# Reordering the opening of a two-layer attention and expert kernel

### Which function is being tuned?

```python
q = einsum('nle,fe->nlf', layernorm(x), Wq); k, v = (einsum('nle,fe->nlf', ctx, W) for W in (Wk, Wv))   # 16 heads of 16
attn = einsum('nhqd,nhkd->nhqk', q, k) / sqrt(16)
attn = where(padding_mask[:, None, :, None], attn, -inf)
attn = where(attention_mask[:, None], attn, -inf)
x = x + softmax(attn) @ v @ Wo + bo
...
src = layernorm(x)
q, k, v = src @ Wq + bq, src @ Wk + bk, src @ Wv + bv          # second layer's own weights
x1 = layernorm(src + (softmax(q k / 4) @ v) @ Wo + bo)         # times ln1_g, plus ln1_b
e = floor(x1 @ router_w + router_b) mod 4
x = x + layernorm(x1 + relu(x1 @ W1[e] + b1[e]) @ W2[e] + b2[e])
```

### What does the change do?

The opening is reordered. On SyncE the first batch's mask is loaded by itself ahead of the second batch's context, the rest of the masks later; the k parts of block 0 are loaded back before its q parts are stored; the small constants, the weights 7 and bias_qk are loaded later, the last two in block 1. On TensorE block 1's context and k come before block 0's v, twelve fillers ahead of the loop instead of 24, and two units of maxima instead of three ahead of the first scores; unit 0 then computes two heads of maxima at each head of scores. VectorE takes over the split of block 1's k from GpSimd. The rows without a key are computed in blocks 1, 3 and 5, some batches at a time, and the bias fold is in block 2, in another bank.

```diff
         s_w0 = {o: sem(f"first_w_{o}_loaded") for o in "qkv"}
-        s_masks_in = sem("masks_loaded")
+        s_mask0, s_masks_in = sem("first_mask_loaded"), sem("masks_loaded")
         s_ident = sem("ident_bf_ready")
...
         V = {n: vec[:, i, :] for i, n in enumerate(VECS)}
-        N_EARLY, N_LATE = 3 + 2 * 8, 6
+        N_EARLY, N_LATE, N_SECOND = 2 + 8, 6, 3 + 8 + 1
         block = ctx.enter_context(nc.Block())
...
-            def load_stacks(n, half):
+            def load_k_stack(n, half):
...
                                  k_dram[n, p0:p0 + k, :, hs, :].rearrange("r d h k -> (r d) h k")).then_inc(s_stack[n % 2][half], 16)
+            def load_q_stack(n, half):
+                hs = slice(8 * half, 8 * half + 8)
                 sp.wait_ge(s_stored[n % 2]["q"], 16 * (n // 2 + 1))
...
+            def load_stacks(n, half):
+                load_k_stack(n, half)
+                load_q_stack(n, half)
             def store_x1(m):
...
+            mask_rows = m_d.rearrange("(n p) e -> p n e", p=P)
             load_ctx(0)
...
             load_w(0, s_w0["q"])
+            sp.dma_start(mask_u8[:, 0:TT, :], mask_rows[:, 0:TT, :]).then_inc(s_mask0, 16)
+            load_ctx(1)
             load_w(2, s_w0["v"])
-            load_ctx(1)
             load_x(1)
-            sp.dma_start(mask_u8, m_d.rearrange("(n p) e -> p n e", p=P)).then_inc(s_masks_in, 16)
             store_parts(0, "k")
+            load_k_stack(0, 0)
             store_parts(0, "q")
-            load_stacks(0, 0)
-            load_stacks(0, 1)
+            load_q_stack(0, 0)
+            load_k_stack(0, 1)
+            load_q_stack(0, 1)
+            store_parts(1, "k")
+            sp.dma_start(mask_u8[:, TT:TILES, :], mask_rows[:, TT:TILES, :]).then_inc(s_masks_in, 16)
+            load_k_stack(1, 0)
             load_x(2)
             load_ctx(2)
-            store_parts(1, "k")
             store_parts(1, "q")
-            load_stacks(1, 0)
-            sp.dma_start(pad_sb[:, :], io["pad"]).then_inc(s_early, 16)
-            load_vec(0, 3, s_early)
+            load_q_stack(1, 0)
             for c in range(NB):
...
                 if c == 0:
+                    sp.dma_start(pad_sb[:, :], io["pad"]).then_inc(s_early, 16)
+                    load_vec(0, 3, s_early)
                     load_x(3)
-                    load_wo(7, s_early)
                     load_wo(3, s_early)
-                    sp.dma_start(bias_qk[:, :, :], io["bias_qk"]).then_inc(s_early, 16)
                 if c + 4 < NB and BLOCKS[c + 4][0] == 0:
...
                         load_w(n, s_w1in)
+                    sp.dma_start(bias_qk[:, :, :], io["bias_qk"]).then_inc(s_w1in, 16)
+                    load_wo(7, s_w1in)
                 if c == 2:
...
             def bank_six_left(n):
-                if n in (1, 2):
+                if n >= 1:
                     pe.wait_ge(s_full["k"], n)
-                if n == 3:
-                    pe.wait_ge(s_bvw, 1)
-                if n >= 4:
-                    pe.wait_ge(s_full["k"], n)
+                if n == 5:
+                    pe.wait_ge(s_bo1, 1)
...
                         pe.wait_ge(s_x1, n - 2)
-                    if n == 2:
-                        pe.wait_ge(s_bo1, 1)
                     if n == 0:
...
                         pe.wait_ge(s_x1, m)
+                    else:
+                        pe.wait_ge(s_early, 16 * N_EARLY)
                 last = half_project(b_seven, 4 * a + 3, o_t, t)
...
                 pe.wait_ge(s_bvr, 1)
-                pe.wait_ge(s_full["k"], 3)
+                pe.wait_ge(s_full["k"], 5)
                 for c in range(KC):
...
                 pe.wait_ge(s_bvw, 1)
-                pe.wait_ge(s_early, 16 * N_EARLY)
-                pe.wait_ge(s_full["q"], 3)
                 for c in range(KC):
-                    last = mm(b_seven[:, 0:E], bv_wide[:, c, :], w_attn[:, 7, c, :], start=(c == 0), stop=(c == KC - 1))
+                    last = mm(b_six[:, E:2 * E], bv_wide[:, c, :], w_attn[:, 7, c, :], start=(c == 0), stop=(c == KC - 1))
                 last.then_inc(s_bvo, 1)
...
             pe.wait_ge(s_ident_in, 16)
-            for n in range(2):
-                turn_ctx(n)
-                keep_busy(2)
-                for t in range(KC):
-                    project_k(n, t)
-                keep_busy(4 - 2 * n)
-                turn_input(n)
-                keep_busy(2)
-                for t in range(KC):
-                    project_q(n, t)
-                keep_busy(2)
-                for t in range(TT):
-                    project_v(n, t)
-            keep_busy(24)
+            turn_ctx(0)
+            keep_busy(2)
+            for t in range(KC):
+                project_k(0, t)
+            keep_busy(4)
+            turn_input(0)
+            keep_busy(2)
+            for t in range(KC):
+                project_q(0, t)
+            turn_ctx(1)
+            keep_busy(2)
+            for t in range(KC):
+                project_k(1, t)
+            for t in range(TT):
+                project_v(0, t)
+            turn_input(1)
+            keep_busy(2)
+            for t in range(KC):
+                project_q(1, t)
+            keep_busy(2)
+            for t in range(TT):
+                project_v(1, t)
+            keep_busy(12)
...
             pe.wait_ge(s_ones, 3)
-            for U in range(AHEAD):
+            for U in range(AHEAD - 1):
                 for i in range(GH):
...
                         keep_busy(2)
-                if U < 2:
-                    turn_max(U)
+                turn_max(U)
             pe.wait_ge(s_bias, 1)
...
                     U = GROUPS * c + g
+                    if c == 1 and s == 0:
+                        pe.wait_ge(s_bias, 2)
                     scores(U, i)
-                    if U + AHEAD < UNITS:
+                    if U == 0:
+                        for N in range(8 + 2 * i, 10 + 2 * i):
+                            max_scores(N // GH, N % GH)
+                        if i == 1:
+                            turn_max(2)
+                    elif U + AHEAD < UNITS:
                         max_scores(U + AHEAD, i)
-                    if i == 0 and U + 2 < UNITS:
+                    if i == 0 and U >= 1 and U + 2 < UNITS:
                         turn_max(U + 2)
...
                         if n == 4 and s == 0:
-                            pe.wait_ge(s_w1in, 16 * 3)
+                            pe.wait_ge(s_w1in, 16 * N_SECOND)
                         if s == 0 and BLOCKS[n][0] == 0:
                             turn_ctx(n)
-                        if s == 1 - BLOCKS[n][0]:
+                        if s == (3 if c == 0 else 1 - BLOCKS[n][0]):
                             turn_input(n)
...
                             project_k(n, s - 2)
-                        if s in (4, 5):
-                            project_q(n, s - 4)
+                        if s - (c == 0) in (4, 5):
+                            project_q(n, s - (c == 0) - 4)
                         if s in (13, 14):
                             project_v(n, s - 13)
-                    if c == 0:
-                        if s == 7:
+                    if c == 2:
+                        if s == 11:
                             turn_bias_v()
-                        if s == 9:
+                        if s == 13:
                             project_bias_v()
...
             take(0, "q")
-            take_v(0)
             copy_ctx(1)
             take(1, "k")
+            take_v(0)
             copy_input(1)
...
                     nc.scalar.activation(probs[:, U % 2, i, :], b_score[i % 2][:, :], ACT.Exp).then_inc(s_exp, 1)
-                    if i == 0 and U + 2 < UNITS:
+                    if i == (U == 0) and U + 2 < UNITS:
                         copy_max(U + 2)
-                    if i == 1 and U + 2 < UNITS:
+                    if i == 1 + (U == 0) and U + 2 < UNITS:
                         shift_row(U + 2)
...
                             copy_ctx(n)
-                        if s == 2 - BLOCKS[n][0]:
+                        if s == (3 if c == 0 else 2 - BLOCKS[n][0]):
                             copy_input(n)
...
                             if n == place(1, 0):
-                                act.wait_ge(s_early, 16 * N_EARLY)
+                                act.wait_ge(s_w1in, 16 * N_SECOND)
                                 act.wait_ge(s_scaled, 1)
                             take(n, "k")
-                        if s == 6:
+                        if s == (7 if c == 0 else 6):
                             take(n, "q")
...
             inverse_root(in_norm, 1)
-            split(1, "k")
             split(1, "q")
...
-            def split_first(o):
+            def split(n, o):
                 k = OPS[o]
-                hi, mid, lo = (parts[:, 0, k, r, :, :] for r in range(3))
-                dve.wait_ge(s_full[o], 1)
+                hi, mid, lo = (parts[:, n % 2, k, r, :, :] for r in range(3))
```

(63 more changed lines are left out.)

### Where does the old version spend its time?

How to read it: one execution, slowest core, us unless ns; L and a number is a source line. 1 busy time by engine, 2 the same in 40 slices (tenths; PEclk the granted TensorE clock), 3 DMA queues, 4 the chain that set the end, 5 groups by cost and what they waited for, 6 DMA issues and landing times.

```text
span 644.9 us, 12598 instructions
## 1 busy us (share of the span) xinstructions
PE 555.9 (86%) x3952; PEld 375.8 (58%) x3955; DVE 402.8 (62%) x1271; ACT 251.4 (39%) x506; POOL 275.2 (43%) x342
## 2 busy tenths in 40 slices
PE   7975699999999999899999997973179999999990
PEld 4643476776676666566666664441137776666670
DVE  6372666676776876776766767755715555555562
ACT  2212255565665565465655565450011111111110
POOL 6404113514525635524535444033034666666652
PEclk8968599999999999999999999886579999999996
DMA  6636355644556555455555435470011112111210
GB/s 175 148 117 154 88 127 139 201 134 129 145 134 168 164 143 134 145 146 144 139 120 158 119 102 166 119 279 33 1 41 41 62 52 62 34 49 55 62 49 15
DMA packets 60467, 72.39 MB, mean 112 GB/s; under 512 B 9465, under 2 KB 50813, under 8 KB 60161
## 3 DMA queue, kind: packets, MB, share of 16 engines
q1 hardware_dynamic: 55744, 63.22, 35.2%
q0 software_dynamic: 3648, 8.40, 4.2%
q10 hardware_dynamic: 1024, 0.13, 0.1%
HBM read 53.90 MB, written 19.27 MB: 113 GB/s over the span
## 4 chain that ended last, share of the span: by engine, by line
PE 51%; DVE 13%; issue 10%; DMA 10%; POOL 8%; SPq 5%; ACT 1%; POOLq 0%; DVEq 0%; ACTq 0%
PE bank L672 9%; PE bank L690 8%; PE bank L553 6%; PE bank L419 6%; PE bank L413 6%; PE bank L535 5%; PE bank L515 4%; DMA stack<-q_parts 3%; PE bank L539 3%; DMA q_parts<-parts 3%; SPq L312 2%; DMA k_parts<-parts 2%; PE bank L681 2%; DVE junk_max L1064 2%; SPq L284 2%
## 5 line engine op out<-in xcount | busy, mean ns | idle before, releaser
L801 ACT ACTIVATE probs<-bank 128x512 f32<-128x512 f32 x256 | 150.7, 596 | 145.9 <-PE bank L539 93.5
L1064 DVE CUSTOM_DVE_ANT_0 junk_max<-bank,bias_all 128x256 bf16<-128x256 f32 x256 | 96.1, 419 | 69.4 <-PE bank L515 69.1
L1067 DVE TENSOR_REDUCE rowmax<-bank 128x2 bf16<-128x512 f32 x128 | 86.2, 685 | 54.3 <-PE bank L515 53.6
L535 PE MATMUL bank<-stack 97*128 97x256 bf16 x512 | 116.4, 281 | 1.6 <-ACT probs L801 1.4
L515 PE MATMUL bank<-stack 96*128 96x256 bf16 x512 | 101.8, 282 | 11.8 <-DMA stack<-q_parts 8.3
L672 PE MATMUL bank<-w,o_t 128*128 x152 | 71.9, 617 | 0.8 <-ACT o_t L828 0.6
L553 PE MATMUL bank<-probs,v_ones 128*32 128x256 f32 x1024 | 70.4, 394 | 2.0 <-ACT probs L801 2.0
L413 PE MATMUL bank<-w,w_attn 128*128 128x256 f32 x256 | 70.6, 402 | 0.8 <-ACT w L718 0.5
L848 POOL TENSOR_TENSOR rstd_output<-var_eps_output,neg_half 128x2 f32<-128x2 f32 x35 | 25.1, 717 | 104.5 <-DVE var_eps_output L1028 103.8
L690 PE MATMUL bank<-w,stack 128*128 x304 | 68.8, 380 | 0.4 <-ACT stack L833 0.4
L690 PEld LDWEIGHTS bank<-w,stack 128*128 128x128 f32 x304 | 57.7, 190 | 16.1 <-issue 9.3
(11 more groups left out here) (150 smaller groups left out, 785.7 us busy)
## 6 DMA issues: line engine op xcount, KB each, us to landing
w<-in_w SPq DMA_DIRECT2D x16, 512.0 KB, 8.1
k_parts<-parts SPq DMA_DIRECT2D x16, 384.0 KB, 4.2
q_parts<-parts SPq DMA_DIRECT2D x16, 384.0 KB, 3.2
stack<-k_parts SPq DMA_DIRECT2D x32, 192.0 KB
stack<-q_parts SPq DMA_DIRECT2D x32, 192.0 KB
stack<-k_parts SPq DMA_DIRECT2D x32, 128.0 KB
stack<-q_parts SPq DMA_DIRECT2D x32, 128.0 KB
w<-in_ctx SPq DMA_DIRECT2D x8, 256.0 KB, 8.0
```

Source lines behind the costliest of these rows:

```text
L535: last = mm(dst, stack_k[0:SHIFT_ROW + 1, n % 2, h, k * P:(k + 1) * P], stack_q[0:SHIFT_ROW + 1, n % 2, h, :], start=True, stop=(a == 1))
L801: nc.scalar.activation(probs[:, U % 2, i, :], b_score[i % 2][:, :], ACT.Exp).then_inc(s_exp, 1)
L1064: last = nc.vector.tensor_tensor_reduce(junk_max[:, TT * (i % 2) + t, :], b_max[i % 2][:, t * SEQ:(t + 1) * SEQ], bias_all[:, b * TT + t, ...
L1067: last = nc.vector.tensor_reduce(rowmax[:, U % 2, TT * i:TT * i + TT], b_max[i % 2][:, :].rearrange("p (t k) -> p t k", t=TT), AX.X, ALU.max)
```

### What were the times without the change?

| | us |
|---|---|
| median of 3 runs | 646.07 (644.58 to 646.42) |
| the profiled execution's own time | 646.73 |
| span of its trace | 644.9 |
| TensorE matmuls (PE) busy | 555.9 (86%) |
| VectorE (DVE) busy | 402.8 (62%) |
| ScalarE (ACT) busy | 251.4 (39%) |
| GpSimd (POOL) busy | 275.2 (43%) |

### What happened to the run time?

New time over old: 0.9887, so faster.

The changed kernel takes 637.78 us (median of 4 runs, 635.66 to 641.93) beside 646.25 for the kernel before (644.58 to 646.62): the ratio estimated from all the runs is 0.9887, with a 95% interval from 0.9844 to 0.9929 (the two medians alone divide to 0.9869). By the medians that is 8.5 us less, where 15 were forecast. The profiled execution of the changed kernel took 635.66 us, with a span of 633.9.

A forecast was written before the change was run, and what follows sets the result against it. Around the change, data and bookkeeping were taken to set the time, not the array. The terms 9.1 + 1.5 + 2.8 + 2 = 15.4 us, off 646.07, gave 631.0 us, 8 times in 10 between 625.0 and 638.0.

The forecast's parts named there:

- the removed stop: Block 0: VectorE waits for bias_qk and TensorE for VectorE, 5.8 and 3.3 us; moving the bias fold saves 9.1 us of waiting.
- the fillers: Ahead of the loop: 23 fillers took 5.34 us, so taking out twelve of the 24 saves 2.8 us.
- the moved maxima: Opening: one unit of maxima goes behind the first scores, where part hides; about 2 us net, doubled maxima in unit 0 included.
- 1.5 of clock: Block 0: TensorE's clock was at its lower level behind the stop on bias_qk; removing that stop saves another 1.5 us.
- The reduction of the masks, cut in three: Block 0: cut in three along with the bias fold's move to block 2; no cost of its own in the sum.
- The wait for the second block's stack: TensorE's wait of 3.0 us probably stays in some form: stores and loads issued earlier, but the loop asks earlier too.
- what the opening gains is kept to the end: Blocks from 1 on are full, so the time gained in the opening stays gained to the end.
- The way to the slower side that the prediction named: Block 1's stack lands no earlier, weight 7's eight loads stop TensorE at block 2; near 648 us; chance of slower 0.03.

### Why was the prediction right in direction and wrong in size?

The main cause of the measured gain is the removed stop in block 0. With the rows without a key and the bias fold alone moved, and the old opening kept, the kernel took 634.64 us beside 644.75; with the reordered opening alone it took 648.2 beside 644.88. The prediction added 4.8 us for the reordered opening (2.8 for the fillers and 2 for the moved maxima) to 10.6 for the stop. That was the failure: alone the reordered opening loses 3.3 us, and in the whole change it leaves the start of block 1 at 77.94 us instead of the 73.34 without it. (Alone it also issues bias_qk, for which block 0 then still waits, 4.7 us later.)

**The removed stop (the wait for bias_qk in block 0) was put at 10.6 us, 9.1 of waiting and 1.5 of clock. In size this held, in part by luck.** With the stop alone removed block 1 started at 73.34 us instead of 86.31, 13.0 us earlier. The waits came out near their price (8.8 us less idle time from unit 1 to block 1), and so did the clock (1.9 us less for the same matmuls). What the sum left out are the matmuls of the bias fold, at both ends of the move. They left block 0, where they took 0.69 and 2.08 us at the lower clock; 8.8, 1.9 and 2.8 make 13.4, and unit 1 had begun 0.5 us later. And they came to block 2, which took 27.01 us instead of 24.78 in the changed kernel, with the fold alone moved, and with the q store, the lead and block 2's projection put back, and 24.78 where the fold was left in block 0. There they are 0.38 and 1.13 us, with a wait of 1.03 us for VectorE. Net the move is worth 10.8 us, near the 10.6 forecast, because two errors (13.0 for 10.6, and 2.2 for none) nearly cancel. The reduction of the masks, cut in three, was priced at nothing and cost nothing that shows: block 1 took 25.23 us instead of 25.18.

**The fillers were put at 2.8 us. This step failed.** They were taken for work that holds the maxima up, because they ended at 32.86 us and the maxima began at 32.70. What held the maxima up was the first stack (the parts of q and k, loaded back from DRAM, that the maxima read): with twelve fillers they ended near 30.15 and TensorE stood idle for 2.00 us, until the stack was there at 32.14. So the 2.8 us were 0.6 at most. With the old opening and its 24 fillers, in the kernel with the fold alone moved, TensorE also waited for that stack, 0.36 us, until 33.25. The lower clock, which had begun at 36.7 us and ended at 47.0, now began at 32.6 and lasted to 53.1. How much time that cost stays open: with 24 fillers again the median was 640.31 us, and block 1 started 1.7 us earlier in an execution that was 1.6 us ahead before the first of these fillers.

**The unit of maxima moved behind the first scores was put at 2 us net, with the doubled maxima in unit 0 inside it. This step failed.** The first score needs the shift row of unit 0 (its negated maxima), whose 2 KB transfer was issued at 36.53 us; it held TensorE until 42.19, and before the change the third unit of maxima had filled that time (first score at 42.50). So 0.3 us was gained ahead of the loop. Inside it unit 0 took 13.1 us from its first to its fifth score instead of 7.7, with eight heads of maxima beside four of scores at the lower clock, and with a wait of 1.41 us for the context of batch 2, which the reordered queue issues at 41.34 us instead of 27.70. With three units ahead again it took 8.8, with 0.80 us of that wait left. The Trainium skill ("DMA: Bandwidth & Descriptors", Rules for kernel authors) says to issue a transfer early, compute, and wait on it late; the trace agrees, in that the two computations taken out here were what covered two transfers, with 2.00 and 2.14 us of idle time in their place.

**The wait for the second block's stack, 3.0 us, was said to stay in some form. It did, and the step missed that the stack itself came later.** The prediction had its stores and loads issued earlier. The k store was (27.04 us instead of 28.20). The q store was put behind loads that wait for the k store to land: it went out at 41.92 us instead of 29.70, and unit 1 began at 57.77 instead of 53.79. With that one store put back block 1 started at 73.97 us instead of 77.94, but the time was 638.14 us, because block 1 then took 28.96 us instead of 25.23: 2.0 us of waiting for the stack of block 2 and 1.7 us of lower clock behind that wait. With that store, the lead and the times of block 2's projection in block 0 put back together, block 1 started at 71.82 us, took 25.22, and the kernel took 631.84 us. So the loss is in these three parts of the reorder. With the store or the lead put back alone another wait took the gain; which of the lead and the later projection makes block 2's stack late was not taken apart.

**That what the opening gains is kept to the end** can't be judged finely. In the changed kernel blocks 1 and 2 took what they took before, but for the 2.2 us of the bias fold. But with the q store or the lead put back alone, block 1 gave back 3.7 and 3.9 us, to the wait for the next stack and the lower clock behind it. And in blocks 13 to 15 one execution of before took 63.37 us at a granted clock of 0.92 and one of after 60.89 at 0.97, with the same matmuls. Differences of this kind go with the spread of the times, of up to 8.6 us within one kernel.

The way to the slower side that the prediction named, that the eight small loads of weight 7 stop TensorE at block 2, did not come: TensorE waits for no transfer in block 2. Its other half, that the stack of block 1 lands no earlier while the loop starts earlier, came in a stronger form, as the stack landed 4.0 us later.

### What carries over to other kernels?

A filler, or work done ahead of need, may be covering a transfer. Before it is taken out or moved, find when the data that the next instruction needs will land; the trace of before doesn't show that wait, since the work ends at the same time. A stop that costs 9 us of idle time is worth removing by itself, and the work in it should be priced at both ends of the move: here 2.8 us of matmuls left a stretch at the lower clock, and 2.2 us came to the block that took them. In a chain of store, reload and wait, a load that waits holds up every store issued behind it on the same queue. And before a start that came 1 or 2 us earlier is put down to an edit, compare the two traces ahead of the first instruction that the edit touches.

### What did the runs show that was not expected?

The store of 384 KB of k parts, issued at 27.04 us, landed 12.5 us later (13.3 before the change), though the DMA share of the core was only 0.14 to 0.17 in the stretch from 36 to 40 us, which holds its last 3.6 us:

```profile
36.00:38.00 2.00, 1.55 (x7) 0.57 (x7) 1.22 (x7) 0.27 (x1) 0.00 (x0) 0.50 0.14 53
38.00:40.00 2.00, 1.04 (x5) 0.21 (x3) 1.72 (x10) 0.00 (x0) 0.00 (x0) 0.50 0.17 44
```

A store of the same size, that of q at 41.92 us, took 4.6 us. The Trainium skill ("DMA: Bandwidth & Descriptors", Anatomy of one DMA) fits a transfer by about 2.0 us and its bytes over 436 GB/s, which as an estimate is 2.9 us for 384 KB; that fit is for transfers issued by GpSimd, and here the measured 4.6 and 12.5 us decide. The shift row of 2 KB, issued on ScalarE's queue while that store was in flight, held TensorE until 5.7 us after its issue; the Trainium skill (the same page, Issuing engines are not separate DMA queues) has the transfers of all issuing engines run on the same 16 DMA engines. No run here shows what that cost the row. What made the k store slow was not tested.

Two executions with the same code up to there were 1.6 us apart before the first instruction that their kernels do not share. The eight projection matmuls at 12.31 us took 3.60 us after the change and 2.01 with 24 fillers, at granted clocks of 0.50 and 1.00 in their first 2 us. And a wait of 2 us for a stack inside a full block cost nearly twice that: with the q store put back 1.99 us of waiting and 1.74 of slower matmuls behind it.
